# Grouped attention half of a two-layer kernel: VectorE's first row maximum of every second pair moves one slot ahead of that slot's reciprocal and copy

## What was changed

In the lists of slots, the maxima of a slot r of the grouped half were those of unit i = r % 2 of pair (r - 64) // 2, each in its own slot, ahead of the slot's reciprocal and copy (both only in odd slots). Now the first maximum of every second pair, which stood alone in the slot with r % 4 = 2, is taken in the slot before it: behind that slot's own maximum and ahead of its reciprocal and copy. No operation, size, buffer or semaphore count differs, and no other engine's program.

```diff
                     if there(f):
                         if r < 64:
                             row_max(UNITS * f + r)
-                        if r >= 64:
+                        if r >= 64 and r % 4 != 2:
                             biased_max(f, (r - 64) // 2, r % 2)
+                        if r >= 64 and r % 4 == 1:
+                            biased_max(f, (r - 64) // 2 + 1, 0)
                         if r >= 67 and r % 2:
                             reciprocal_g(f, (r - 67) // 2)
                         if r >= 71 and r % 2 and not (f == B - 1 and (r - 71) // 2 >= ON_SCALAR):
```

## The computation

```python
scores = jnp.einsum('bhqd,bhkd->bhqk', Q, K_rep) / scale
scores = scores + polarity_bias[None] + (1.0 - gtp[None]) * NEG
attn = jax.nn.softmax(scores, axis=-1)
out = jnp.einsum('bhqk,bhkd->bhqd', attn, V_rep)
out = out.transpose(0, 2, 1, 3).reshape(Bx, Tx, H_Q * D_HEAD)
return out @ Wo
```

## Where the time went without the edit

| | before |
|---|---|
| time, median of 3 runs | 4244.7 us (4243.14 to 4250.77) |
| the profiled execution's own time | 4247.6 us |
| its span on the core | 4245.9 us |
| TensorE busy | 3878.1 us, 91% |
| VectorE busy | 3016.7 us, 71% |
| ScalarE busy | 2604.1 us, 61% |
| GpSimd busy | 2399.8 us, 57% |
| granted TensorE clock, mean | 0.98 |

### One profiled run, no edit

One profiled execution on the slowest core, in us unless ns is written; L12 is line 12 of the kernel. 1 busy time (PEld: TensorE's weight loads), 2 busy tenths in 40 slices (PEclk: granted clock), 3 DMA queues, 4 the chain that ended last, 5 costly groups with the idle time before them and its releaser, 6 DMA issues. The chain is left out here.

```text
span 4245.9 us, 105007 instructions
## 1 busy us (share of the span) xinstructions
PE 3878.1 (91%) x37020; PEld 2547.2 (60%) x37020; DVE 3016.7 (71%) x8878; ACT 2604.1 (61%) x6236; POOL 2399.8 (57%) x3856
## 2 busy tenths in 40 slices
PE   3999999999999999999999999868799999999998
PEld 1565656556556556565565566556566666666666
DVE  4676776767667767766777676773678778787776
ACT  2656556556566565565665655523577777777776
POOL 3657557566575565665765756436455555454452
PEclk8999999999999999999999999879899999999999
DMA  4323334243243333342432333214424324233230
GB/s 130 76 77 88 79 78 95 68 98 81 71 99 76 73 89 81 86 95 60 106 77 74 86 80 76 58 63 106 75 48 61 60 48 70 46 57 60 49 59 22
DMA packets 171255, 316.54 MB, mean 75 GB/s; under 512 B 24432, under 2 KB 114864, under 8 KB 165424
## 3 DMA queue, kind: packets, MB, share of 16 engines
q1 hardware_dynamic: 165616, 300.38, 33.1%
q0 software_dynamic: 3968, 5.25, 0.8%
q10 hardware_dynamic: 1152, 4.19, 0.3%
HBM read 126.38 MB, written 32.31 MB: 37 GB/s over the span
## 5 line engine op out<-in xcount | busy, mean ns | idle before, releaser
L1526 POOL TENSOR_SCALAR l_prob_wo<-l_prob_wo,l_recip_g 128x384 f32<-128x384 f32 (+3 forms) x768 | 927.6, 1218 | 296.2 <-DVE l_recip_g L995 292.2
L2082 DVE TENSOR_REDUCE l_neg_max<-l_bank 128x1 f32<-128x512 f32 x1024 | 680.8, 684 | 241.4 <-PE l_bank L1921 239.2
L2234 ACT ACTIVATE l_pts<-l_bank 128x512 f32<-128x512 f32 x1024 | 593.1, 596 | 296.7 <-PE l_bank L1936 287.8
L1348 ACT ACTIVATE l_prob_wo<-l_prob_wo,l_neg_max_g 128x128 f32<-128x128 f32 (+3 forms) x1024 | 571.1, 559 | 317.4 <-DVE l_neg_max_g L989 311.6
L976 DVE CUSTOM_DVE_ANT_0 l_bank<-l_bank,l_mask 128x128 f32<-128x128 f32 (+3 forms) x1024 | 501.1, 500 | 322.2 <-PE l_bank L632 314.1
L1340 ACT ACTIVATE l_pts<-l_bank 128x128 f32<-128x128 f32 (+3 forms) x1024 | 437.5, 436 | 420.4 <-PE l_bank L650 404.1
L989 DVE CUSTOM_DVE_ANT_0 l_prob_wo<-l_bank,l_bias 128x128 f32<-128x128 f32 (+3 forms) x1024 | 475.7, 483 | 275.4 <-PE l_bank L683 253.2
L694 PE MATMUL l_bank<-ident,l_prob_wo 128*128 128x128 f32 x2560 | 432.9, 285 | 80.4 <-POOL l_prob_wo L1526 35.0
L694 PEld LDWEIGHTS l_bank<-ident,l_prob_wo 128*128 128x128 f32 x2560 | 293.9, 143 | 313.4 <-issue 180.3
L1921 PE MATMUL l_bank<-next_ks,l_qs 96*128 96x512 bf16 x1024 | 393.1, 384 | 29.7 <-DVE l_neg_max L2082 22.9
L1936 PEld LDWEIGHTS l_bank<-l_qs,next_ks 128*128 128x128 bf16 x4096 | 303.6, 97 | 181.3 <-ACT l_pts L2234 30.6
(11 more groups left out here) (278 smaller groups left out, 8081.3 us busy)
## 6 DMA issues: line engine op xcount, KB each, us to landing
l_bias<-bias SPq DMA_DIRECT2D x128, 512.0 KB, 4.5
l_qs<-parts SPq DMA_DIRECT2D x384, 64.0 KB
l_qs<-l_qs SPq DMA_DIRECT2D x90, 256.0 KB
l_x<-in_x SPq DMA_DIRECT2D x32, 512.0 KB, 4.7
l_kT<-l_bias SPq DMA_DIRECT2D x128, 128.0 KB, 3.3
l_qT<-l_arena SPq DMA_DIRECT2D x128, 128.0 KB, 3.1
l_qT<-l_bias SPq DMA_DIRECT2D x128, 128.0 KB, 3.0
l_prob_wo<-in_Wo SPq DMA_DIRECT2D x15, 1024.0 KB, 4.8
```

Of the source, the lines that this page charges most:

```text
L1348: nc.scalar.activation(prob[qt][:, i, :], prob[qt][:, i, :], ACT.Exp, bias=neg_max_g[:, k:k + 1], scale=-1.0, accum_out=sums_g[:, k:k + 1] ...
L1526: nc.gpsimd.tensor_scalar(prob[qt][:, i, :], prob[qt][:, i, :], recip_g[:, k:k + 1], None, ALU.mult).then_inc(s.g_scaled, 1)
L2082: nc.vector.tensor_reduce(neg_max[:, n % (2 * UNITS):n % (2 * UNITS) + 1], S[n % SB][:, :], AX.X, ALU.max, negate=True).then_inc(s.max_rea ...
L2234: nc.scalar.activation(pts[:, q % 2, u % H, :, :], TB[u % 2][:, :].rearrange("p (j q) -> p j q", j=NT), ACT.Exp, scale=DS ** -0.5).then_in ...
```

## A guess before measuring

The prediction took TensorE to bound the grouped half: 64 groups x 0.63 us of stall gave 40 us, less 10 for old GpSimd waits, about 30 us more. It forecast 4275 us, 0.7% slower, range 4240 to 4315.

## On the chip

New time over old: 1.0238, so slower.

The changed kernel took 4347.8 us (median of 4 runs, 4345.7 to 4354.2) against 4247.7 us (4243.1 to 4253.1) of the kernel before, measured together: a ratio of 1.0238, 95% interval 1.0225 to 1.0250, so 2.4% slower. The profiled execution has a span of 4344.0 us, 98.1 us more than before. 92.3 us of them had come up when the last maximum of the grouped half started (2883.8 us into the span, before 2791.5), so nearly all of the time is lost while this stage runs.

The account below looks back on a forecast made before the run.

Parts of the forecast that it names:

- Direction and mechanism: Grouped half: the moved maximum delays VectorE's copy and stalls TensorE, with no earlier reciprocal for the pair; slower, chance 0.65.
- The delay of the copy: VectorE in the group shown: moved maximum 0.68, reciprocal and scaling 0.49, copy 0.69; copy ends at about 1037.90, 1.14 us later.
- The size: Whole kernel: about 30 us more, 4275 us, 0.7% slower, range 4240 to 4315.
- That a fill hides the stall: Grouped half: a fill in the two slots between hides the 0.63 us stall; only 64 long-tile groups without one count.
- The stall of a group: TensorE's next transpositions, through at 1037.27, then need the bank: about 0.63 us stall, 40 us over 64 groups.
- the credit for old waits: TensorE in the grouped half: part of the stall replaces waits for GpSimd (35.0 us in all); 10 us taken off.
- The rival cause: Rival from the experiments, without a stated chance: the loss runs through the reciprocal, which GpSimd gets late and so scales late.

## Afterwards

### Why the kernel became slower, and where the prediction was right and wrong

**The cause.** The moved maximum holds back VectorE's copy, and TensorE then waits for the bank that this copy frees. TensorE's waits for the copy rose from 25.6 to 138.3 us; net of the waits for GpSimd and ScalarE that they replaced, TensorE stood idle 74.9 us longer ahead of its transpositions (80.4 to 155.3 us), of a span that grew by 98.1 us. An experiment shows it: with the maximum in the same slot but behind reciprocal and copy, the kernel took 4257.3 us instead of 4347.8 us. The mechanism is one of an engine that works in order. The maximum had to wait for a transposition (0.52 us in one group), and everything behind it waited too, though it was ready. The Trainium skill, page "TensorE: Matmul & The Clock Gate", section "Architectural detail: the array is 16× 32×32, not 1× 128×128", says that VectorE's queue is strictly first in, first out; the traces agree: the reciprocal, which ran inside that wait before, ran behind the maximum after.

**Direction and mechanism: right.** The prediction said that a maximum in front of the copy delays the copy and stalls TensorE, and that ScalarE would gain nothing since the pair's second maximum keeps its place. It came so: ScalarE's waits for maxima rose from 311.6 to 338.3 us.

**The delay of the copy: right.** Predicted was a copy 1.14 us later. Measured from the start of the transpositions to the end of the copy, the time went from 1.38 to 2.56 us in one group of slots, 1.18 us more. Its two parts, too, could be measured. With the reciprocal and VectorE's scaling back in front of the maximum the kernel took 4296.8 us, so the maximum alone costs about 49 us. With the reciprocal left behind the maximum and only the 0.35 us of scaling put behind the copy it took 4291.9 us: this scaling, no longer hidden in the wait for the transposition, cost 56 us by itself where the copy stood behind it (measured against the changed kernel, clock included). In sequences at full clock the difference is 2.3 us (172.1 against 169.8 us), an estimated 37 us of the 56 over 16 sequences; the rest goes with TensorE's clock, which was low for 47.8 us against 10.2 us.

**The size: wrong.** The prediction was 30 us more, 4275 us, at most 4315; it came out at 100 us more, 4347.8. Three terms of the sum were mis-sized:

- *That a fill hides the stall.* This is the step that failed. In every four slots TensorE works on two pairs, with short tiles (128 and 256 keys) or long ones (384 and 512 keys); a fill is a product of another stage put between its transpositions. The prediction counted only the four groups of long tiles in each sequence that have no fill in the two slots between, and put zero for all others. Adding up TensorE's idle time ahead of its transpositions by group of four slots, those four rose by 43.2 us over the 16 sequences; but the other four groups of long tiles rose by 27.3 us, and the short ones by 7.7 us (the slots behind the last group fell by 3.4 us). In one group with a fill, the fill took 1.02 us and 0.76 us of waiting remained: the copy ended 2.6 us behind the start of the transpositions, and transpositions and fill together filled less than 2 us. A fill hides a delay only up to its own length, and this was not compared with a row. With the short tiles alone changed, the kernel took 4259.5 us, 12 us more than before.
- *The stall of a group and the credit for old waits.* The stall, 0.63 us, was taken from a group in which TensorE was late because it waited for GpSimd, and then 10 us were taken off for such waits. TensorE waited 95.1 us in the 64 groups without a fill, 1.49 us each, and 51.9 us of waits had been there before. By luck the two errors nearly cancelled: 43.2 us net against the 40 us (30 us with the credit). In that group the end of TensorE's transpositions was also read too early (1037.27 us into the span), from a row that stopped at the edge of its view with three of them. The whole row, below, has five and ends at 1037.63; this changes little, as the fifth is the one that needs the freed bank.

```profile
1036.72 0.91 PE L694 MATMUL l_bank<-ident,l_prob_wo 128*128 128x128 f32 x5 [0.68 <-POOL l_prob_wo L1526]
```

- *The clock.* It had no term. In the frames of the changed kernel (one frame for each sequence) the granted clock was at 0.50, that is 1.2 GHz instead of 2.4, in 12 stretches of together 47.8 us; before, in one of 3.4 us. Frames without such a stretch grew by 4.1 us on average (the same six frames of both traces, from 168.0 to 172.1 us), all fifteen measured frames by 5.7 us; the 1.6 us between them are about 25 us over 16 sequences. By the Trainium skill, page "TensorE: Matmul & The Clock Gate", section "Terms", the penalty is about the time at the low clock times the share that is withheld; as an estimate, (47.8 - 3.4) x 0.5 = 22 us, which agrees with the frames.

Idle time ahead of the transpositions, 74.9 us, and the clock, about 25 us, make about 100 us, against 98.1 us of the span. TensorE's totals agree: with the same 37020 matmuls its busy time rose by 26.0 us (3878.1 to 3904.1 us) and all its idle time by 72.1 us.

**The rival cause: not in the changed kernel.** GpSimd, too, got its reciprocal later, and its idle time for it rose from 292.2 to 368.6 us. That cost nothing that can be seen: with the reciprocal exactly as late (1.42 us behind the start of the transpositions) but the scaling out of the copy's way, 56 of the 100 us were gone, and what was left was no more than with the reciprocal early (4291.9 against 4296.8 us). There is a limit to it: with the reciprocal behind both the maximum and the copy, and the copy in front of the maximum, the kernel lost 48 us (4295.5 us), though TensorE's wait for the copy was only 14.0 us. TensorE's waits for GpSimd's scaling ahead of its transpositions were longer there (51.7 us instead of 35.0 us), which covers only a part of the loss.

**Open.** That the wait for the buffer itself (0.52 us) is worth what the timeline says was not tried; it would take a kernel with a buffer of its own for the moved maximum. By which path a still later reciprocal costs its 48 us is open. Why the clock fell in one frame and not in the next is not settled either: with the maximum behind reciprocal and copy it was low for 13.7 us, though TensorE's waits were those of before.

### What to carry to other kernels

On an engine that works in order, don't put work with a wait of its own in front of work that frees a buffer for the busiest engine: compute when the copy behind it would end, and compare that time with when the busiest engine comes back for the buffer, group by group, including those in which a fill stands between. Small work that ran for nothing inside a wait (here 0.35 us of scaling) is paid for, most of it, once it stands behind the wait. And the busiest engine may lose clock as well, as it did here; add a term for it.

### What the runs showed of the hardware

In the stretch shown here TensorE's granted clock fell though the engine had stood idle for less than 1 us at a time. The rows are the time just ahead of the fall and the low stretch, from the changed kernel (stretch, us; busy us of PE, PEld, DVE, ACT and POOL with counts; granted clock; share and GB/s of DMA), and then TensorE's timeline there:

```profile
581.00:584.40 3.40, 3.19 (x28) 2.69 (x24) 3.36 (x13) 2.61 (x7) 1.02 (x2) 1.00 0.00 0
584.50:587.80 3.30, 3.21 (x15) 1.83 (x17) 1.42 (x7) 1.16 (x5) 1.38 (x2) 0.50 0.00 0
```

```profile
580.35 1.13 PE L683 MATMUL l_bank<-l_kT,l_qT 64*128 64x512 f32 x4 [0.60 <-DVE l_neg_max_g L989]
581.41 1.09 PE L694 MATMUL l_bank<-ident,l_prob_wo 128*128 128x128 f32 x8
582.34 1.85 PE L826 MATMUL l_bank<-l_w_r,l_xnT 128*128 128x8 f32 x16
584.59 0.66 PE L694 MATMUL l_bank<-ident,l_prob_wo 128*128 128x128 f32 x2 [0.40 <-DVE l_pts L1008]
585.18 3.08 PE L711 MATMUL l_bank<-l_pts,l_v 128*64 128x256 f32 x16
```

Before the clock fell, the engine had been idle 0.60 us ahead of the second scores and had run transpositions and the router's matmuls (L826); it was idle 0.40 us as the clock fell, and then the 16 matmuls of L711 took 3.08 us, where 16 of the same form took 1.73 us in another sequence, at full clock. Of the 12 low stretches, 7 began 78 to 82 us behind the frame's first grouped maximum, near this place of the frame. Why there was not tested.
